# Two chains of gate and sum, half a round apart, over one line of expert blocks

## The edit

There are two chains now, one for each pair, each with its own PSUM bank, sum buffer, norm, gate and semaphores. The program for each engine is written as generators, one per chain, and merged() advances them in turn, chain 1 half a round behind chain 0. The blocks take turns of nine: chunk 0, 2, 1, 3 in layer 1, then in layer 2. With 18 blocks in each of four rounds, the first rounds and the last ones of the chains have no blocks. Pair 0's scatter for layer 3 now follows its own routing, after all blocks; pair 1's comes behind it. Four chunks of split x and of weights are kept instead of two. Layer 3's tiles reuse the blocks' buffers for some of theirs. In the attention of layer 1 the first four query projections go to four banks instead of one, and its query buffers are zeroed after the first norm instead of before. A barrier of layer 0 moves behind the experts of layer 0.

```diff
+POINTS = (8, 8, 12, 12, 10, 10)
...
 def block_order():
 
-    return [(1 + (n - 1) // 2, 2 * pair + (n - 1) % 2, b)
-            for pair in range(PAIRS) for n in range(1, 5) for b in [SHARED] + list(range(SHARED))]
+    return [(1 + n // 2, 2 * pair + n % 2, b)
+            for n in range(4) for pair in range(PAIRS) for b in [SHARED] + list(range(SHARED))]
+
+
+def merged():
...
+    half = lambda n, h: (POINTS[n] // 2 + (POINTS[n] % 2 if h else 0)) if 0 <= n < len(POINTS) else 0
+    for t in range(len(POINTS) + 1):
+        if t == len(POINTS):
+            yield 0
+        for h in range(2):
+            points = [half(t, h), half(t - 1, 1) if h == 0 else half(t, 0)]
+            blocks = NB1 if 1 <= t < 5 else 0
+            total, issued = sum(points), 0
+            for i in range(total):
+                pair = (i + h) % 2
+                if not points[pair]:
+                    pair = 1 - pair
+                points[pair] -= 1
+                yield pair
+                while issued < blocks * max(i - 1, 0) // (total - 2):
+                    yield None
+                    issued += 1
+    yield 1
+
+
+def follow(part, chains):
+
+    for turn in merged():
+        if turn is None:
+            part.block()
+        else:
+            next(chains[turn], None)
+    part.finish()
...
+        self.eng.activation(k.sa[q % PAIRS][:], k.ps[6][:], ACT.Copy).then_inc(line.a_copied, 1)
...
+        if p - 3 == self.last(self.copied):
+            self.copy_sum()
...
+                if pair == 0:
+                    route.scatter(g, 0, 0, PAIR * K3)
...
-                    if pair:
-                        route.scatter(g, pair - 1, 3 * n, min(3 * n + 3, PAIR * K3))
-            route.scatter(g, PAIRS - 1, 0, PAIR * K3)
+            follow(PoolPart(line, g), [chain(pair) for pair in range(PAIRS)])
+            for pair in range(1, PAIRS):
+                route.scatter(g, pair, 0, PAIR * K3)
...
+    query_bank = lambda c, q: pQ if c else k.ps[q]
...
+            q.bank, q.sum = k.ps[(4, 7)[i]], k.sa[i]
```

More of the change, by code:

```diff
@@ L1193, with group, __init__ @@
 PAIRS = CHUNKS // 2
[L1199 to L1208, removed]
-def block_order():
-    return [(1 + (n - 1) // 2, 2 * pair + (n - 1) % 2, b)
-            for pair in range(PAIRS) for n in range(1, 5) for b in [SHARED] + list(range(SHARED))]
+POINTS = (8, 8, 12, 12, 10, 10)
+def group(c, l):
+    return (l * 2 + c % 2) * PAIRS + c // 2
+def block_order():
+    return [(1 + n // 2, 2 * pair + n % 2, b)
[26 more added lines that the diff above has]
+    part.finish()
 class Part:
-    def __init__(self, line, gate, eng):
-        self.line, self.gate, self.k, self.eng = line, gate, line.k, eng
+    def __init__(self, line, eng):
+        self.line, self.k, self.eng = line, line.k, eng
         self.order = block_order()
@@ L1225, in __init__ @@
         self.done = 0
[L1226 to L1229, removed]
+        self.copied = 0
         self.weighted, held, issues = [], None, 0
-        for layer, chunk, n in self.order:
-            routed = n != SHARED
-            use = (layer, chunk, n) if routed else None
+        for use in self.order:
+            routed = use[2] != SHARED
             if routed and use != held:
@@ L1245, in last_use, with last, finish, __init__ @@
         return all(x is None or x[0] != w[0] for x in self.weighted[p + 1:])
[L1247 to L1255, removed]
-        pass
[L1258 to L1269, removed]
+    def last(self, q):
+        return (q + 1) * NB1 - 1
+    def finish(self):
+        pass
 class TensorPart(Part):
+    def __init__(self, line, gates, eng):
+        super().__init__(line, eng)
+        self.gates = gates
     def up(self):
@@ L1305, in late @@
         w, out, first, last = (k.d1, k.d2)[layer - 1], k.ps[6], n == SHARED, n == SHARED - 1
-        if first and sum_at(chunk, layer - 1):
-            pe.wait_ge(line.a_copied, sum_at(chunk, layer - 1))
+        q = p // NB1
+        if first and q:
+            pe.wait_ge(line.a_copied, q)
         if first and chunk == 0:
@@ L1323, in block, with copy_sum @@
         self.weights(p)
[L1325 to L1348, removed]
-class ScalarPart(Part):
-    def silu(self):
+class ScalarPart(Part):
+    def copy_sum(self):
+        k, line, q = self.k, self.line, self.copied
+        self.eng.wait_ge(line.down_done, self.last(q) + 1 + line.SLOTS_H)
+        if q >= PAIRS:
+            self.eng.wait_ge(line.a_turned, q - PAIRS + 1)
+        self.eng.activation(k.sa[q % PAIRS][:], k.ps[6][:], ACT.Copy).then_inc(line.a_copied, 1)
+        self.copied += 1
+    def block(self):
         k, line, p = self.k, self.line, self.at
@@ L1399, in block, with __init__ @@
         self.at += 1
+class PoolPart(Part):
+    def block(self):
+        self.at += 1
 def norm_at(c, n):
-    return c // 2 * 10 + (c % 2 if n == 1 else (0, 2, 3, 6, 7)[n - 1] + c % 2 * 2)
-def sum_at(c, l):
-    return c // 2 * 4 + l * 2 + c % 2
+    return c % 2 if n == 1 else (0, 2, 3, 6, 7)[n - 1] + c % 2 * 2
 class Gate:
-    def __init__(self, k, norm):
-        self.k, self.norm = k, norm
+    def __init__(self, k, norm, pair):
+        self.k, self.norm, self.pair = k, norm, pair
         (self.turned, self.hi, self.lo, self.logits, self.act, self.centred, self.ready, self.wT, self.wT_hi,
-         self.wT_lo) = (k.sem("gate_" + n) for n in (
+         self.wT_lo) = (k.sem(f"gate{pair}_" + n) for n in (
             "turned", "hi", "lo", "logits", "act", "centred", "ready", "wT", "wT_hi", "wT_lo"))
@@ L1454, in tensor @@
             t = slice(j * P, (j + 1) * P)
-            last = three_pass(pe, k.ps[4][:, j * n:(j + 1) * n], xh[:, t], xl[:, t],
+            last = three_pass(pe, k.bank[:, j * n:(j + 1) * n], xh[:, t], xl[:, t],
                               k.gth[:, c0:c0 + n], k.gtl[:, c0:c0 + n])
         last.then_inc(self.logits, 1)
[L1458 to L1461, removed]
-        else:
-            part.read = c // 2 * 4 + 2 + c % 2 + 1
@@ L1466, in scalar, with tensor_weights, bank_free @@
-    def scalar(self, act, part, c, l):
+        for _ in range(5 if l < 2 else 4):
+            yield
+        self.leave(c, l)
+    def tensor_weights(self, pe):
+        if self.waiting:
+            k, (c, l) = self.k, self.waiting
+            pe.wait_ge(self.ready, self.at(c, l) + 1)
+            for j in range(T):
+                last = pe.transpose(k.bank[0:E1, j * P:(j + 1) * P], k.c16[:, j, :], k.ident)
+            last.then_inc(self.wT, 1)
+    def bank_free(self, eng, n):
+        if n < 2:
+            if n:
+                eng.wait_ge(self.wT_lo, n)
+        elif n < 5:
+            eng.wait_ge(self.wT_lo, n)
+        else:
+            eng.wait_ge(self.centred, 3)
@@ L1474, in scalar @@
                 .then_inc(self.act, 1)
         else:
-            act.wait_ge(self.centred, c // 2 * 4 + (l - 1) * 2 + c % 2 + 1)
+            act.wait_ge(self.centred, (l - 1) * 2 + c % 2 + 1)
             sg = k.sg[:, :, 0:n]
             act.activation(sg, sg, ACT.Exp).then_inc(self.act, 1)
[L1479 to L1487, removed]
+        for _ in range(5 if l < 2 else 4):
+            yield
@@ L1493, in vector @@
-        fill("logits")
+        v.tensor_tensor(xl[:], k.bank[:], xh[:].bitcast(F32), ALU.subtract).then_inc(self.lo, 1)
+        yield
         sg = k.sg[:, :, 0:n]
@@ L1596, in vector @@
         v.wait_ge(self.ranked, pair + 1)
-        ranks = k.ps[7][:, 0:n].rearrange("p (t n) -> p t n", n=E3)
-        counts = k.ps[7][:, n:n + E3]
+        bank = k.chain[pair].bank
+        ranks = bank[:, 0:n].rearrange("p (t n) -> p t n", n=E3)
+        counts = bank[:, n:n + E3]
         v.tensor_tensor(r.cum[:], counts.unsqueeze(2).to_broadcast([P, E3, PAIR]),
@@ L1979, in first @@
                 norm.vector(v, 0, rows_of(0))
+                for t in k.qd:
+                    v.memset(t[:].bitcast(F32), 0.0)
+                v.drain().then_inc(s.zeroed, 1)
                 clear(0)
@@ L2203, in expert_layers @@
 def expert_layers(nc, k, d):
-    s = Names(**{n: k.sem("f_" + n) for n in ("mix_loaded", "mix_free", "l2", "xT", "x_hi", "x_lo", "stored", "wT_zero")})
-    norm = NormByScale(k, "f_norm", k.xn)
-    rows_of = lambda c: [k.x[:, c * T + j, :] for j in range(T)]
-    gate = Gate(k, norm)
-    line = Line(k)
     tile = [slice(j * P, (j + 1) * P) for j in range(T)]
     by_tile = lambda ps: ps.rearrange("p (t d) -> p t d", d=P)
+    rows_of = lambda c: [k.x[:, c * T + j, :] for j in range(T)]
+    stored, wT_zero = k.sem("f_stored"), k.sem("f_wT_zero")
+    sems = [Names(**{n: k.sem(f"f{pair}_" + n) for n in ("mix_loaded", "mix_free", "l2", "xT", "x_hi", "x_lo")})
+            for pair in range(PAIRS)]
+    norms = [NormByScale(k.chain[pair], f"f{pair}_norm", k.chain[pair].xn) for pair in range(PAIRS)]
+    gates = [Gate(k.chain[pair], norms[pair], pair) for pair in range(PAIRS)]
+    line = Line(k)
     route = Route3(k, d)
     tiles = Tiles(k, d, route)
```

(199 more changed lines are left out.)

199 lines of the change are left out of this document (83 added, 116 removed).

## The program it belongs to

```python
weights, idx = _gate(x, w_gate)                        # layer 1: sigmoid, 2 of 4 groups, 4 of 16 experts
combine = (jax.nn.one_hot(idx, E) * weights[..., None]).sum(1)
g = jax.nn.silu(jnp.einsum('th,efh->tef', x, w1_e))
u = jnp.einsum('th,efh->tef', x, w3_e)
routed = jnp.einsum('tef,ehf,te->th', g * u, w2_e, combine)
shared = _swiglu(x, w1_s, w3_s, w2_s)
...
y = jnp.einsum('tei,eid,te->td', a, w2, c)             # layer 2: softmax, the same sizes
z = jax.nn.silu(xt @ ws1) * (xt @ ws3) @ ws2
...
logits = xf @ gate_w.T                                 # layer 3: softmax, 2 of 8 experts of 352
topw, topi = jax.lax.top_k(probs, TOP_K)
```

## Baseline

| what | value |
|---|---|
| median of three runs | 1145.66 us (1144.54 to 1150.63) |
| the profiled execution | 1144.76 us, span 1142.9 us, mean TensorE clock 0.805 |
| TensorE, VectorE, ScalarE, GpSimd busy | 67%, 53%, 36%, 21% of the span |
| start of layers 1 and 2 (the first GpSimd memset there) | 599.70 us |
| chain that ended last, share of the span | PE 23%, DVE 11%, ACT 4%, issue 3%, POOL 3% |

### One profiled run, no edit

How to read it: one execution, slowest core, us unless ns; L and a number is a source line. 1 busy time by engine, 2 the same in 40 slices (tenths; PEclk the granted TensorE clock), 3 DMA queues, 4 the chain that set the end, 5 groups by cost and what they waited for, 6 DMA issues and landing times. The chain is left out here.

```text
span 1142.9 us, 14863 instructions
## 1 busy us (share of the span) xinstructions
PE 767.1 (67%) x4126; PEld 577.6 (51%) x4126; DVE 610.0 (53%) x1688; ACT 409.3 (36%) x872; POOL 244.6 (21%) x323
## 2 busy tenths in 40 slices
PE   2664433427999518978985877761678766399995
PEld 1453331216888404645653655431555543299995
DVE  2457555644555425667555755744565564444554
ACT  1221111425666312654542242331223332255542
POOL 0111266700000262443001001101201211230323
PEclk9775655768999855988896998975698897599998
DMA  7400014755666333456322000000000000122312
GB/s 257 175 9 1 16 40 139 245 173 158 195 185 194 101 95 102 139 167 186 93 79 113 1 9 10 10 0 9 15 1 16 17 10 7 31 79 63 88 43 65
DMA packets 102595, 95.32 MB, mean 83 GB/s; under 512 B 12746, under 2 KB 80642, under 8 KB 102274
## 3 DMA queue, kind: packets, MB, share of 16 engines
q1 hardware_dynamic: 96386, 81.94, 23.9%
q0 software_dynamic: 6144, 12.60, 3.8%
HBM read 57.71 MB, written 32.59 MB: 79 GB/s over the span
## 5 line engine op out<-in xcount | busy, mean ns | idle before, releaser
L1359 ACT ACTIVATE s<-ps 128x512 f32<-128x512 f32 x72 | 43.0, 597 | 112.7 <-PE ps L154 112.6
L1311 PE MATMUL ps<-h,d 128*128 128x512 f32 x144 | 78.9, 631 | 5.4 <-DVEq L1398 5.4
L219 POOL TENSOR_TENSOR ve<-mv,eps 128x4 f32<-128x4 f32 x24 | 4.7, 197 | 348.3 <-DVE mv L213 348.3
L231 ACT ACTIVATE xn<-x,nb,rs 128x128 f32<-128x128 f32 x96 | 39.5, 481 | 108.8 <-POOL nb L224 108.8
L720 POOL DMA_INDIRECT slot_in<-xn_all,r_dest x64 | 66.1, 1032 | 43.5 <-DVE r_dest L713 18.8
L1390 DVE TENSOR_TENSOR h<-s,ps 128x512 f32<-128x512 f32 x72 | 49.0, 681 | 34.3 <-ACT s L1359 31.0
L1987 DVE TENSOR_REDUCE hl<-ps 128x4 fp32r<-128x512 f32 x64 | 44.0, 688 | 42.1 <-PE ps L2097 40.0
L1707 DVE TENSOR_TENSOR th<-ts,ps 128x352 f32<-128x352 f32 x62 | 32.3, 521 | 57.4 <-ACT ts L1748 57.4
L2061 ACT ACTIVATE s<-ps 128x512 f32<-128x512 f32 x64 | 38.2, 597 | 68.5 <-PE ps L2111 64.6
L1449 PE MATMUL ps<-const,xn 128*128 128x128 f32 x48 | 11.7, 391 | 73.4 <-ACT xn L231 73.4
L274 DVE TENSOR_TENSOR e_h<-s,ps 128x320 f32<-128x320 f32 x64 | 31.2, 488 | 40.2 <-ACT s L264 32.1
(11 more groups left out here) (435 smaller groups left out, 2262.7 us busy)
## 6 DMA issues: line engine op xcount, KB each, us to landing
slot_in<-zero SPq DMA_DIRECT2D x26, 320.0 KB, 3.6
e_rgu<-in_w SPq DMA_DIRECT2D x32, 256.0 KB, 2.7
l_keys<-k SPq DMA_DIRECT2D x16, 256.0 KB, 2.4
l_values<-v9k SPq DMA_DIRECT2D x4, 1024.0 KB, 7.2
e_rdn<-in_w SPq DMA_DIRECT2D x32, 128.0 KB, 2.4
kd<-l_keys SPq DMA_DIRECT2D x64, 64.0 KB
d<-l_values SPq DMA_DIRECT2D x16, 256.0 KB, 3.8
qd<-q SPq DMA_DIRECT2D x64, 64.0 KB, 2.1
```

Of the source, the lines that this page charges most:

```text
L231: last = act.activation(xn[:, j, :], x[j], ACT.Identity, scale=k.rs[:, j:j + 1], bias=k.nb[:, j:j + 1])
L1311: pe.matmul(out[:], w[:, n * P:(n + 1) * P], k.h[p % line.SLOTS_H][:], start=first, stop=last, skip_group_check=True).then_inc(line.down_d ...
L1359: self.eng.activation(k.s[g][:], k.gu[g][0][:], ACT.Silu).then_inc(line.silu, 1)
```

## Timing with the edit

The kernel now needs 5.1% less time.

| what | before | after |
|---|---|---|
| median | 1147.8 us (4 runs, 1144.54 to 1150.63) | 1088.7 us (4 runs, 1084.42 to 1093.27) |
| ratio to before, 95% interval | 1 | 0.9487 [0.9437, 0.9536] |
| profiled execution, span | 1142.9 us | 1082.4 us |
| mean granted TensorE clock | 0.805 | 0.832 |
| first memset of layers 1 and 2 | 599.7 us | 590.9 us |

The change makes the kernel 5.1% faster. The two traces split the 60.5 us between the profiled executions without a remainder: layers 1 and 2 start 8.8 us earlier; the first block comes 18.9 us later after that start (32.5 instead of 13.6); from the first block to the last it takes 101.9 us less (240.1 instead of 342.0; of the 342.0, 45 us were the stretch without blocks between the pairs); from the last block to the first tile of layer 3 31.3 us more (74.0 instead of 42.7); from there to the end 144.9 us in both.

The account below looks back on a forecast made before the run. Layers 1 and 2 were held back by a hole without blocks and one chain filling neither engine, VectorE needing about 3.5 us a block, TensorE 3.4. Sum: -42 - 25 - 2 + 6 + 26 = -37 us, so 1109 us, range 1085 to 1133.

Parts of the forecast that it names:

- the start: Start of layers 1 and 2: round 0 of chain 0 shares VectorE before any block, about 6 us added.
- the tail: From the blocks' end to layer 3: pair 0 routes and scatters only after the blocks, about 62 us, 26 more.
- The hole between the pairs: Between pair 0's last round and pair 1's first, no blocks fill TensorE; removing this saves about 42 us.
- the fuller rounds: Inside the blocks, two chains give waiting in-order engines other work: 3.9 instead of 4.25 us a block, 25 us less.
- the 3.9: Time in us taken for each of 72 blocks, with VectorE needing about 3.5 and TensorE about 3.4.
- The last round beside chain 1: In the tail, pair 0's last round, run beside chain 1 after the blocks, takes some 30 us.
- The first queries: Attention of layer 1: four query banks give perhaps 2 us.
- The way to a slower end: Fixed merged order makes engines wait: blocks 4.7 us, tail costs 35, end near 1175 us; slower by over 0.5%: 0.09.

## Review

### Why the prediction was right, and where it was not

The forecast was 1109 us, faster, with 1085 to 1133 us as the range; 1088.7 us is faster and inside, near the lower end. The direction was right, and for the reason given: with a second chain, the engines have something else to do while the first one waits. The sizes were not right. In the profiled executions the stretch from the first block to the last gave 34.9 us more than forecast and the attention 6.8 us more, while the start and the tail took back 12.9 and 5.3 us. That the time still lies inside the range is in part luck, since these errors offset each other.

The main cause of the outcome is that two chains run at the same time, half a round apart, over eighteen blocks a round. With the rest of the change in place, the chains one after the other, blocks at the points where the kernel before had them and pair 0's scatter in pieces as before, the time was 1145.5 us, a ratio of 1.0002 [0.9963, 1.004] to the kernel before; with the chains half a round apart it is 0.9487 [0.9437, 0.9536]. In the traces the stretch from the first block to the last shrinks from 342.0 to 240.1 us.

- The hole between the pairs was priced as a gain of 42 us, and the fuller rounds as 25 us, by 3.9 instead of 4.25 us a block. The step that failed is the 3.9. In the traces the stretch without blocks between the pairs was 45 us long, near the 42; but the stretches with blocks fell from 297.9 to 240.1 us, by 57.8 instead of 25, and a step from block to block took 3.4 us. The 3.9 was 3.5 us for VectorE and 3.4 for TensorE, taken as what the engines need, with a margin on top. No run shows these two as what they need: after the change TensorE is busy for 209.0 and VectorE for 169.4 us of the 72 blocks, 2.9 and 2.4 us each with the chains' work, so that 3.4 came out is no proof of them. Nor was it counted that TensorE's busy time itself shrinks.
- Of the 57.8 us, 40.6 are idle time of TensorE (71.7 to 31.1) and 17.2 its busy time (226.2 to 209.0), at a granted clock of 0.98 instead of 0.88 to 0.90. Two full rounds after the change, of 66.8 and 62.1 us, have TensorE busy for 57.1 and 54.1 us at 0.97; as many blocks in two rounds one after the other took 78.7 us in the kernel before, 60.7 busy at 0.91, and 81.8 us in the changed program with the chains in turn, 64.0 busy at 0.87. So the larger part of the gain in the blocks is pauses filled, the rest busy time at a higher clock. That the clock rises because the pauses go is argued from these rows; no run held the one and changed the other.
- That the hole is a gain of its own did not show in the one order that was tried. With chain 1 four rounds behind, and the blocks again at the points of before, there is no stretch without blocks between the pairs, but the two shared rounds have nine blocks each: 1129.4 us, only 16 us below the run one after the other. These two rounds lasted 44.3 and 62.1 us. In the longer one TensorE stood for 28.7 us, 19.9 of them in two waits for chain 0's norm and routing, with blocks of chain 1 behind them in its order. With eighteen blocks such a round takes 62 to 67 us. An order with more blocks ahead of those two waits was not tried, so how much of the hole can be had alone stays open.
- The half round between the chains was not priced at all. With both chains at the same point the kernel took 1111.4 us (0.9698 [0.9634, 0.9763]), and the blocks 258.7 us instead of 240.1. A full round then took 70.4 instead of 66.8 us with nearly the same idle time of TensorE, 10.1 and 9.7 us, but a clock of 0.90 instead of 0.97. So the sum of the pauses alone does not set the clock.
- The start was forecast to cost 6 us, because the first round of both chains shares VectorE, and cost 18.9: the first block's SiLU comes 32.5 us after the stage's start instead of 13.6. Sharing is the small part. With the blocks spread evenly but the chains one after the other it came at 29.8 us already, so about 16 us come from the points at which the blocks are issued. One early block, which the kernel before issued ahead of the rest, flatters the kernel before: the second block came at 22.5 us before and 34.0 after, 11.5 later.
- The tail was forecast to cost 26 us, because pair 0 is routed and scattered only after the blocks, and cost 31.3. The mechanism was right: the slots took 5.0 us (904.42 to 909.38), the scatters 20.1, and 7.6 passed to the first tile's SiLU. The last round beside chain 1 was sized at 30 us and took about 41 from the last block's SiLU; from the turn of its sum to the routing it took 35.3 us, where a single chain before took 24.1.
- The first queries were forecast to give 2 us. The attention ended 8.8 us earlier in the profiled execution; with its edits undone the kernel took 1100.3 us (0.9602 [0.9535, 0.967]). The first scores came 9.0 us after the first query instead of 14.6, which is the part that repeats: 8.0 to 9.0 in all six kernels with the edits, 14.6 in both without.
- The way to a slower end was that engines wait head to head in a fixed merged order, at 4.7 us a block. In the blocks it did not come, at 3.4 us each. At the end it did: the 11.2 us more of pair 0's last round, 5.1 of them waits of VectorE for chain 1, and the 19.9 us of waits with chain 1 four rounds behind. Where the blocks are issued matters as well: with the chains one after the other and the blocks spread evenly over a chain's points, the rounds took 43 to 45 us instead of 38 to 41, and the whole 1172.4 us. What the engines waited for there was not traced.

What stays open: whether the 20 us of scatters at the end could be hidden behind other tiles wasn't tried, nor the points of before with the chains half a round apart.

### What to carry to other kernels

When in-order engines alternate between a long dependency chain and independent blocks, look at how long a round of the chain lasts and how much of it the engines are idle: here a second chain gave 5.1% when it brought its own blocks into the same round, and 1.4% when it only closed the gap, in an order with new waits. Try an offset between the chains: half a round was worth 22.7 us of 1111.4 here. Price the work that loses its cover at the end as a term of its own, since it falls where nothing is left to hide it, and price it beside the other chain, not alone. Ask also whether the loss of pauses gives back clock: TensorE's busy time is not fixed when its clock changes.

### What the runs showed of the hardware that was not expected

The attention of layer 1 took 167.3, 168.1, 173.6, 173.7, 173.9 and 175.2 us from its first query to the next stage in six kernels in which its code is the same; 178.2 and 180.9 us in the two with the old code. One profiled execution of each therefore does not size an effect of a few microseconds there.

In the kernel before, from 440 to 460 us TensorE is busy for 19.79 of 20 us at a granted clock of 0.50, and the clock comes to 0.93 only in the next 10 us:

```profile
440.00:450.00 10.00, 9.79 (x49) 6.88 (x50) 5.81 (x14) 2.39 (x4) 7.48 (x8) 0.50 0.56 152
450.00:460.00 10.00, 10.00 (x52) 6.95 (x51) 5.00 (x16) 3.25 (x7) 3.06 (x7) 0.50 0.39 112
460.00:470.00 10.00, 10.00 (x71) 5.98 (x70) 5.12 (x10) 7.07 (x14) 6.22 (x7) 0.93 0.67 194
```

The mean clock of 0.50 is the lower level, 1.2 GHz. A row of full busy time is thus no proof of full speed; the clock column has to be read beside it.
